# Eight-core conv, attention and MoE block: another static order for every engine's steps

## The diff under test

All hours of `TIMETABLE` are replaced. The set of steps, the work of each step, the number of buffers and every other line stay. With the hours change the order of each engine's steps and the PSUM bank of each TensorE step. The first lines of some entries (each entry has one hour for each group):

```diff
@@ -105,376 +105,376 @@
 TIMETABLE = """
-    hot: 1513
-    csum: 2330
-    eoff: 2143
-    zT: 2126 2471 3274 4310 6324 8569 9996 11343 13128 15279 16680 20182 20416 25576 28816 31224 33248 36313 39202
-    pos1: 2145
-    z: 1640 1984 2578 2824 5995 7798 9763 11021 12843 15039 16262 18858 19776 23484 24989 27504 30493 32384 35236
-    w1lo: 1977
-    zl: 1914 2378 2754 3996 6217 8261 9920 11267 13033 15196 16517 19023 20337 23924 26261 30375 31456 33574 36712
-    bi: 2818 3207 4060 4449 5238 6440 7872 8520
-    pos: 2440
-    ld: -1 570 798 1026 5249 6509 8438 10017 12090 14476 15221 16738 18386 21213 23619 26717 29044 31710 34183 37023
-    lp: 21244 21276 21584 21648 22423 32958 34117 37414 41996 44449 46720 49794 52389 55988 58379 61546 63316 65318
-    in0: 22738 24565 27200 29640 33663 36469 38464 41835 44399 47309 50509 53160 56266 58411 61598 64073 66461 69006
-    out0: 23229 25623 28611 30555 34149 36991 39674 42917 45266 48284 51963 53910 57516 59484 63013 65654 67161
-    comb: 25071 28548 30492 33265 37163 39912 41934 45880 47762 51502 53780 56865 59421 61822 65366 68446 69919
-    sto: 25368 28766 30627 33734 37351 40247 42102 46078 47949 51703 53920 56995 59583 62038 65602 68599 70077 72163
...
+    hot: 2065
+    csum: 3879
+    eoff: 3996
+    zT: 4770 5175 5705 6091 8831 9998 11648 13667 14824 17178 18152 19941 21561 23353 30014 32197 34306 37216 40568
+    pos1: 2975
+    z: 3315 4190 5145 5701 8280 9544 11378 13388 14493 16839 17788 19276 21239 23040 24000 28774 31688 34527 36967
+    w1lo: 3531
+    zl: 4112 5036 5624 6010 8706 9916 11545 13544 14716 17085 18004 19471 21432 23272 24265 30365 32714 34683 37768
+    bi: 4674 5182 6076 6518 7200 8345 9486 10081
+    pos: 3268
+    ld: -1 2392 2658 2924 7453 8570 10623 11944 13612 15125 16974 18240 19899 21691 23290 27924 30788 33585 36050
+    lp: 23634 23751 23850 23930 24145 34026 35227 38309 43737 45410 47756 50900 53653 56955 59837 62946 65079 67233
+    in0: 25408 27062 28797 31032 35016 37626 39766 43137 46020 48702 51879 54724 57810 60377 63467 66420 68898 71637
+    out0: 25687 27477 30108 31778 35533 38350 41015 44101 46880 49843 52726 55632 58404 61149 64730 68305 69699 72391
+    comb: 27678 29822 32043 34519 38608 40935 43315 47288 49200 53198 55552 58783 61395 63957 67293 70779 72768 74419
+    sto: 27890 29990 32192 34746 38779 41106 43464 47437 49389 53378 55755 59058 61544 64124 67474 70972 72943 74589
...
```

More of the change, by code:

```diff
@@ L117 @@
[L117 to L146, removed]
@@ new lines @@
+    q: 4941 5430 5999 7054 9020 10507 11819 14220 15541 17694 18779 20654 21779 25290 31435 34067 35735 38739 41408
+        44356 48398 49421 52047 55147 57885 60800 63541 66302 69352 73307 76155 77260
+    v: 4975 5346 5914 6918 9086 10540 11877 14135 15871 17557 18862 20841 21812 25323 31543 34599 36498 39531 42555
+        45743 48451 49678 53113 55255 58005 60908 63574 66335 70189 73617 76188 77486
+    s0: 5083 5523 6229 7465 9222 10881 12212 14732 16070 17828 19612 21469 23258 28871 31685 34326 35923 39357 42362
+        45279 48609 49586 52316 55897 58590 61587 63844 66513 69920 73701 76374 78086
@@ new lines @@
+    s1: 5201 5788 7088 7946 10287 11128 13355 15002 16653 18335 19961 22700 24926 29730 32487 34852 36953 40588 42659
+        46442 48995 50492 53523 56198 58944 62723 64987 66932 70314 73997 77007 78428
+    pT0: 6562 7582 8654 10102 11220 13447 15686 17022 18501 20200 22268 24401 29064 32217 34100 36202 40382 42780
+        43873 48776 50941 52928 56290 58271 61856 63659 66684 70407 74233 76702 78601 80477
+    pT1: 6609 7657 8712 10147 11350 13574 15731 17066 18581 20247 22365 24704 29155 32343 34145 36246 40427 42827
+        44007 48821 50986 52973 56335 58318 61901 63704 66728 70452 74278 76754 78646 80686
@@ new lines @@
+    pT2: 6691 7711 8788 10190 11394 13624 15774 17110 18631 20325 22408 24748 29198 32390 34188 36290 40471 42870
+        44054 48864 51029 53016 56379 58361 61944 63747 66788 70495 74322 76797 78690 80730
+    pT3: 6736 7785 8851 10233 11962 13723 15817 17198 18725 20388 22507 24873 29280 32433 34252 36333 40514 42914
+        44266 48907 51154 53059 56422 59194 61988 63790 67097 70538 74365 76840 78973 80773
+    o0: 6790 7839 8916 10379 12015 13799 15956 17251 18947 20453 22581 25176 29389 32792 34758 36583 40680 43023 44976
+        49087 51953 53277 56495 59248 62041 64267 67373 70648 74499 76894 79078 80827
@@ new lines @@
+    o1: 6813 7861 8939 10402 12038 13821 15978 17274 18969 20476 22604 25199 29411 32814 34781 36605 40702 43045 44998
+        49110 51976 53300 56518 59270 62064 64395 67396 70670 74521 76917 79257 80849
+    o2: 6832 7881 8959 10422 12058 13841 15998 17294 18989 20547 22623 25218 29431 32834 34800 36625 40722 43065 45018
+        49129 51995 53320 56538 59290 62121 64442 67416 70690 74541 76936 79277 80869
+    o3: 6885 7913 9053 10441 12180 14069 16017 17471 19008 20566 22667 25238 29450 32854 34820 36644 40742 43085 45037
+        49149 52015 53339 56557 59347 62140 64462 67435 70709 74560 76975 79297 80928
@@ new lines @@
+    oT: 7002 8038 9170 10625 12304 14253 16162 17641 19283 20688 22820 26816 29678 32994 34945 36841 40850 43235 45227
+        49280 52245 53451 56903 59526 62416 64935 67625 70859 74708 77100 79535 81136
+    onT: 7180 8297 9421 10834 13040 14519 16560 17933 19536 20926 23015 27402 29976 33232 35698 37236 41179 43434
+        45706 49548 52497 53694 57182 59799 62685 65195 67916 71134 74982 77449 79882 81445
+    proj: 7302 8420 9597 10973 13275 14653 16746 18073 19704 21048 23139 27758 30637 33434 35843 37864 41329 43620
+        45940 49764 52646 53843 57402 60042 62866 65761 68038 71336 75131 77737 80234 81595
@@ new lines @@
+    z2T: 8091 9314 11265 12833 14312 16050 17536 19041 20632 22560 24362 28447 31665 34232 36894 39071 42341 44429
+        47268 50585 53427 54798 58569 60780 63936 66605 68878 72296 76134 78554 80998 82753
+    fc10: 8196 9496 11437 12939 14418 16215 17727 19182 20740 22872 24603 28963 31942 34418 37096 39256 42454 44681
+        47409 50799 54035 55377 58682 61048 64092 66831 69385 72556 76272 78733 81188 83363
+    fc11: 8246 9546 11487 12989 14467 16265 17777 19232 20790 22922 24653 29013 31992 34468 37146 39306 42504 44731
+        47459 50849 54085 55427 58732 61098 64142 66881 69435 72606 76322 78783 81238 83413
@@ new lines @@
+    hT0: 9377 9677 12093 13492 14566 16516 19095 19493 21281 24193 24791 29111 32262 35145 37274 39449 43918 44857
+        47675 51073 54320 55796 58862 61313 64290 67151 69561 72848 77367 78891 81364 83647
+    hT1: 9459 9879 12142 13536 14614 16825 19144 19574 21432 24242 24835 29242 32306 35189 37318 39493 43962 44938
+        47719 51117 54364 55840 58906 61357 64357 67195 69605 72892 77411 78935 81408 83691
+    fc2: 9721 10677 12357 13861 14844 17313 19335 19784 21588 24446 25019 29483 32634 35376 37468 39841 44524 45070
+        48240 51426 54566 55989 59036 61679 64532 67467 70013 73094 77817 79100 81950 83850
@@ new lines @@
+    uT: 11538 12514 13776 15137 16497 18546 20368 21262 22983 25963 27838 30422 33514 36914 38514 41554 45372 46423
+        49181 52297 55878 57162 60122 62666 65415 68858 71416 73958 78872 80314 83181 84966
+    kv: 11667 12619 14018 15242 16602 18674 20496 21380 23088 26094 27969 30552 33646 37046 38688 41684 45616 46568
+        49332 52408 56147 57351 60232 62815 65546 69137 71548 74089 79026 80426 83312 85098
+    G: 12756 13215 15391 16377 18218 20116 21325 22451 24292 27167 29333 32579 35090 38216 40327 42968 46619 48535
+        50327 53372 58127 59578 60992 64037 66628 70592 73251 76466 80014 82385 84873 85802
@@ new lines @@
+    mixp0: 22644 43174 64334 86025
+    mixp1: 22792 43287 64415 86142
+    mixp2: 23219 43394 64691 86244
+    mixp3: 23491 43543 64895 86522
+    lp: 23634 23751 23850 23930 24145 34026 35227 38309 43737 45410 47756 50900 53653 56955 59837 62946 65079 67233
+        70273 74593 75632 76521 79494 83809 86680 86721 87187 87228 87269 87771 87812 90676
+    xnT: 25270 26868 28132 30717 34683 36933 38809 42639 45391 48431 51241 54136 56590 60175 62396 65841 67785 69901
+        73977 76562 78520 79995 83050 85782 87751 88135 90656 90929 91748 93159 94920 96531
@@ new lines @@
+    mv1: 2117 2728 3286 3474 7993 8957 10958 13104 14142 16591 17514 18840 20894 22038 23752 28423 31134 34109 36526
+        38768 41887 44344 47132 50304 53478 54684 57961 60628 63522 66398 68670 71861
+    pos1: 2975
+    z: 3315 4190 5145 5701 8280 9544 11378 13388 14493 16839 17788 19276 21239 23040 24000 28774 31688 34527 36967
+        39121 42128 44616 47522 50550 53867 55251 58266 60970 64113 66903 68924 72356
+    wcen: 4010
+    eb: 4764
+    keA: 5012 5421 5962 6995 9117 10810 11933 14230 15908 17590 19003 21013 21920 25358 30777 33028 35623 38222 41015
+        43568 46803 49148 51351 54542 57023 60262 62626 65355 67912 71813 75341 77639
@@ new lines @@
+    ve: 5085 6935 8068 9353 10611 13221 14856 16531 17910 19453 21376 22841 25406 29500 32903 34888 37136 40878 43157
```

(116 more changed lines are left out.)

499 lines of the change are left out of this document (175 added, 324 removed).

## The computation

```python
def _L0_conv_ref(x, ...):                    # windows of 7 x 7, shifted by 3, 8 heads
    y = _ln(x, ln1_w, ln1_b)
    ...
    attn = jnp.einsum('bhqd,bhkd->bhqk', q * scale, k)
    attn = attn + jnp.transpose(bias, (2, 0, 1))[None]
    attn = attn.reshape(Bn, NW, HEADS, WA, WA) + attn_mask[None, :, None]
    attn = jax.nn.softmax(attn, axis=-1).reshape(Bn * NW, HEADS, WA, WA)
    ...
    x = x + out
    z = _ln(x, ln2_w, ln2_b)
    h = jax.nn.gelu(z @ fc1_w.T + fc1_b, approximate=False)
    h = _ln(h, ln3_w, ln3_b)
    return x + (h @ fc2_w.T + fc2_b)

def _L1_attn_ref(x, ...):
    ...
    kv = jnp.einsum('bhnd,bhne->bhde', k, v) / HW     # over the whole image
    out = jnp.einsum('bhnd,bhde->bhne', q, kv)
    ...

def _L1_ffn_ref(x, ...):
    ...
    h = jax.nn.gelu(jnp.einsum('end,edh->enh', xe, W1) + b1[:, None, :], approximate=False)
    y = jnp.einsum('enh,ehd->end', h, W2) + b2[:, None, :]
    ...                                               # the two best experts, weighted

    x = _L0_conv_ref(x, ...)
    t = _to_tokens(x)
    t = t + _L1_attn_ref(_ln_t(t), ...)
    t = t + _L1_ffn_ref(_ln_t(t), ...)
```

## Where the time went without the edit

| | us |
|---|---|
| median of the runs | 1119.15 (1117.38 to 1119.27) |
| span of the profiled execution, slowest core (core 1) | 1118.4 |
| span of the fastest core | 1109.0 |
| busy: TensorE (PE) / VectorE (DVE) / ScalarE (ACT) / GpSimd (POOL) | 940.7 / 852.5 / 759.5 / 658.4 |
| mean granted TensorE clock of the slowest core | 0.915 |

### Profiler output for the unedited kernel

How to read it: one execution, slowest core, us unless ns; L and a number is a source line. 1 busy time by engine, 2 the same in 40 slices (tenths; PEclk the granted TensorE clock), 3 DMA queues, 4 the chain that set the end, 5 groups by cost and what they waited for, 6 DMA issues and landing times. The chain is left out here.

```text
span 1118.4 us, 29975 instructions; the slowest of 8 cores (1109.0 to 1118.4 us)
## 1 busy us (share of the span) xinstructions
PE 940.7 (84%) x9876; PEld 616.4 (55%) x9876; DVE 852.5 (76%) x3375; ACT 759.5 (68%) x1446; POOL 658.4 (59%) x1134
## 2 busy tenths in 40 slices
PE   5757777778788988898898888898988889999997
PEld 2536666666455655555565655555655555544443
DVE  3668988997988778877887898789788777666442
ACT  0325565656687777786777777887777877867764
POOL 1677855664676547655656566666655565456542
PEclk9668886877999998998998899998999989999999
DMA  7000000000020201111101111101111111212222
GB/s 166 16 1 9 6 9 1 13 5 5 7 62 9 60 15 37 38 38 38 35 13 31 42 35 38 39 9 35 38 38 37 36 31 35 63 37 67 68 67 69
DMA packets 31076, 39.10 MB, mean 35 GB/s; under 512 B 7364, under 2 KB 30404, under 8 KB 30660
## 3 DMA queue, kind: packets, MB, share of 16 engines
q1 hardware_dynamic: 30924, 37.19, 12.8%
HBM read 33.49 MB, written 3.69 MB: 33 GB/s over the span
## 5 line engine op out<-in xcount | busy, mean ns | idle before, releaser
L1753 ACT ACTIVATE ht<-ps,packed 128x392 f32<-128x392 f32 x512 | 270.6, 586 | 56.3 <-PE ps L1066 43.6
L1076 PE MATMUL ps<-ht,we 128*64 128x392 f32 x1024 | 199.0, 510 | 4.3 <-ACT ht L1753 2.6
L1066 PE MATMUL ps<-xs,we_hi 128*128 128x392 f16 x512 | 172.5, 337 | 15.3 <-DVE tt L1308 3.9
L1066 PE MATMUL ps<-xs,we_lo 128*128 128x392 f16 x512 | 171.5, 335 | 0.0
L1539 POOL TENSOR_TENSOR sc<-sc,mx 113x392 f32<-113x392 f32 x128 | 108.7, 859 | 49.9 <-DVE mx L1256 49.1
L1076 PEld LDWEIGHTS ps<-ht,we 128*64 128x64 f32 x1024 | 63.8, 137 | 79.5 <-issue 64.2
L1511 POOL TENSOR_TENSOR rs<-ve,cs 98x4 f32<-98x4 f32 x96 | 99.5, 1037 | 11.8 <-POOL ve L1505 0.2
L1439 DVE SCALAR_TENSOR_TENSOR yg<-ps,packed,gb 128x392 f32<-128x392 f32 x128 | 77.4, 616 | 33.7 <-PE ps L1076 19.2
L915 PE MATMUL ps<-cs,pr 113*98 113x113 f32 x512 | 75.5, 301 | 22.0 <-DVE sc L1251 11.3
L1066 PEld LDWEIGHTS ps<-xs,we_hi 128*128 128x128 f16 x512 | 51.4, 100 | 72.7 <-issue 19.1
L1505 POOL TENSOR_TENSOR ve<-mv,cs 98x4 f32<-98x4 f32 x96 | 21.4, 223 | 100.8 <-DVE mv L1209 100.4
(11 more groups left out here) (212 smaller groups left out, 2350.0 us busy)
## 6 DMA issues: line engine op xcount, KB each, us to landing
gb<-gates SPq DMA_DIRECT2D x128, 196.0 KB, 3.8
xg<-in_x SPq DMA_DIRECT2D x32, 98.0 KB
out_y<-yo SPq DMA_DIRECT2D x32, 98.0 KB
bias<-in_rel SPq DMA_DIRECT2D x1, 1200.5 KB, 12.9
bias<-in_w SPq DMA_DIRECT2D x2, 512.0 KB
packed<-in_wts SPq DMA_DIRECT2D x1, 871.5 KB, 7.3
gb<-in_amask SPq DMA_DIRECT2D x2, 300.1 KB
we<-in_w SPq DMA_DIRECT2D x1, 512.0 KB
```

The costliest lines, as they stand in the source:

```text
L1066: last = pe.matmul(bank(f"in{b}", g)[:, 0:GTOK], we1[half][:, 128 * b:128 * (b + 1)], xs[:, g.j % 2, :], start=(half == 0), stop=(half == 1))
L1076: last = pe.matmul(bank(f"out{p}", g)[C * e:C * (e + 1), 0:GTOK], we2[:, b, :], ht[:, b % 8, :], start=(h == 0), stop=(h == 1), skip_group ...
L1753: act.activation(ht[:, b % 8, :], bank(f"in{b}", g)[:, 0:GTOK], ACT.Gelu, bias=be1[:, b:b + 1], scale=1.0 / WSCALE).then_inc(S["h_ready"], 1)
```

## Forecast, written ahead of the run

The prediction took TensorE to bound the kernel, busy for 710 of 830 us in the middle, with unchanged work. From 1119 us it took 6 us for the start and 15 us for the middle: 1098 us, range 1068 to 1125 us.

## Timing with the edit

Run time went down by 2.3%.

The new order is faster: the ratio to the kernel before is 0.9768, with a 95% interval of 0.9739 to 0.9796. On 1118.9 us, the median of the kernel before with a fourth run, that is a gain of 26 us, or about 1093 us. Of the four runs, 1090.63, 1095.29, 1119.34 and 1121.62 us, the last two had one die at a clock of 0.805 to 0.835 and are left out of the ratio; with them the median is 1107.32 us. The profiled execution took 1090.63 us, its slowest core (core 3) 1088.9 us.

What follows compares the result with a forecast made beforehand.

Steps and rivals of the forecast that it cites:

- The step on the start: Start: bias copy about 9 us earlier, so first softmax about 8 us earlier, of which 6 us are kept as gain.
- The step on the middle: Middle 830 us: TensorE idles 120 us; the new order gains one eighth of it, 15 us, clock included.
- The step on the tail: Last 168 us: TensorE idles for 13 us; no gain was taken there.
- The other side: Front/back crossings: planned hours add 12 us idle, clock sinks, start gives nothing: 1132 us; slower by over 0.2% at 0.23.

## Review

### Why the prediction was right, and which of its steps missed

**The main cause of the gain.** TensorE's work is the same in both orders, 862 and 860 us at full clock. What the new order takes away is idle time (177 us down to 168 us) and, by the same account, twice as much in work at the half clock (148 us down to 112 us busy, at most 18 us of span). That is nearly all of the 28.5 us between the two profiled spans (medians of the cores). With the new order up to the first image's mix alone the kernel gained 0.9% (about 10 us), with the new order behind that point alone 1.6% (about 18 us). So roughly two thirds come from the stretches in which one image's front steps and another's back steps cross, and one third from the start. The shares are rough: the gains have intervals of 6 to 13 us and 12 to 24 us, and in the profiled executions the two parts shortened the median span by 7.6 and 15.4 us beside 28.5 us for both.

**What makes the clock fall.** Number the stretches between the first products of the images' mixes: stage 0 runs up to the first, stages 1 to 3 lie between them, and the tail is what follows the last. In stages 1 to 3 the old order has 8.3 waits of TensorE of 2.1 us or more on a core, and behind 7.4 of them the clock falls to the half within 6 us of the wait's start; the new order has 2.6 such waits, with a fall behind 2.5. Shorter waits cost the clock less often (1.5 to 2.1 us: 0.6 falls behind 3.5 waits in the old order, 3.1 behind 7.8 in the new one). In stage 2, where both orders do the same work (197 and 196 us), the span falls from 239.9 to 228.0 us: 6 us less idle and 11 us less busy at the half clock. That the wait itself brings the fall was shown at two places: with matrix products that nobody reads put into two such waits of the old order (2.4 and 2.7 us, left at 0.4 us), the clock did not fall within 6 us on any of the 8 cores, where it had fallen on all 8 without them. At the second of these places, products behind the wait instead of in it left a fall in 12 of 16 cases. The other waits were not tested in this way. The Trainium skill, "TensorE: Matmul & The Clock Gate", section "HAM oscillation — how this bites in real kernels", describes this in a matmul kernel that waits some 3 to 5 us for DMA in each turn of its loop: the wait throttles the clock and the next piece starts cold. This trace agrees, with a shorter wait on an engine: TensorE waited 2.69 us for VectorE's score addition and then had 1.2 GHz for 10.2 us.

How much the clock alone is worth stays open between bounds. The 18 us are an account of where TensorE's time went and count half of the busy time at the half clock. Cores of one execution, which run the same order, give a little less: in the old order's stage 3 the core with 19.1 us busy at the half clock took 238.9 us, the one with 8.2 us took 234.5 us, at the same idle time. That is 0.4 us for each microsecond; a line through the eight cores gives 0.2 in stage 0. So the 36 us less, 28 of them in stage 0, would be worth some 9 to 14 us (an estimate). With products put into one wait of that stage, 7 us less at the half clock came with a span 1.0 us shorter, which is within what two executions of the old order differ by there (235.6 and 236.9 us).

**The step on the start: its mechanism in part, its size by chance.** The prediction said that the copy of the bias can run about 9 us earlier, that the first softmax then starts about 8 us earlier, and that 6 us of this stay. The copy ran 11 us earlier (41.44 to 30.10 us). Its masking came 7 us earlier (50.52 to 43.57 us), but the first score addition only 1.35 us (54.27 to 52.92 us), and the first softmax exponential began later (61.41 before, 62.78 us after). The earlier masking ran on GpSimd ahead of the next token split. In front of the score addition VectorE had a normalisation that waited 3.05 us for that split and then took 5.10 us beside the next masking; the same four instructions took 0.98 us elsewhere in that start. The Trainium skill, "Advanced Engine Details and Errata", section "VectorE Performance Modes", has VectorE's second SBUF port as shared with GpSimd, so that GpSimd's instructions and those of VectorE that use both ports block each other. The stretched instruction fits that, and no run here isolates it. The start was still worth about 10 us, by another way. Up to the first mix TensorE's idle time did not fall (74.4 and 75.1 us), but it was busy at the half clock for 28 us less (90 down to 63 us). So in about the same 260 us the new order does 11 us more of its work (153 instead of 142 us at full clock), and the later stages have less to do.

**The step on the middle: the right direction and size, the wrong weight.** The prediction took one eighth of the 120 us of TensorE idle time, 15 us "clock included". Behind the first mix the measured gain is about 18 us, or 22 us without the loss in the tail. The idle time of the three crossing stages fell from 91 to 77 us; the clock, which got no term of its own, gave some 7 us more by the same account (58 down to 44 us busy at 1.2 GHz there). A forecast for such a change should name the clock as a term.

**The step on the tail missed.** It said that the tail gives nothing. It took 4 us more (135.1 to 139.2 us), and 16 instead of 10 us of TensorE idle time. With the old order put back behind the last mix, the tail took 133.8 us and the kernel was 3.3% faster than the one before instead of 2.3%. So this part of the new timetable is worse than the old one. In it VectorE waits 32.5 instead of 24.3 us for TensorE's projection and 15.0 instead of 9.7 us for the gates' transfers (medians of the cores); which of the two brings the other was not tested.

**The other side** was that planned hours would open waits at the crossings and sink the clock (1132 us: 1119 us, 12 us of idle time, and 1 us left for the clock, for which no row gave a price). The opposite happened at the crossings: the waits of 2.1 us or more went from 8.3 to 2.6 on a core, though those of 1.5 to 2.1 us went from 3.5 to 7.8. In the tail TensorE's idle time did grow.

The total, forecast as 21 us of gain, came out as 26 us, inside the range. Its two terms were each somewhat too small (6 us for the start against some 10 us, 15 us for the middle against some 22 us), and the loss in the tail, for which it had no term, made up for a part of that.

### What to carry to other kernels

When the work of an engine is fixed and only its order changes, cut both traces at the same points of the work and split each stretch into idle time, time at the half clock, and the rest; the last must be equal, and the first two are all an order can win. Look at the few long waits of TensorE before the many short ones, as they cost the wait and often the clock behind it. A new order is worth testing by parts: here its tail was worse than the old one, and the mix of both was the fastest, 3.3% below the kernel before.

### What was not expected of the hardware

Much of the clock's falling repeats from core to core. The same wait of the old order (2.7 us ahead of group 26's transposes, 2.8 us ahead of group 19's sums, 4.1 us ahead of group 4's gate transposes) had a fall behind it on 8 of 8 cores, while a wait of 1.7 us ahead of a transpose of tokens (at about 413 us) had one on none. TensorE was 86 to 89% busy in all these stages. Length alone does not decide: behind a wait of 2.5 us ahead of a later transpose (at about 446 us) the clock fell on 4 of 8 cores. Products put behind a wait mostly ran at the half clock themselves, at least in part: 16 of them took 3.43 us there, where 20 that lay in a wait took 2.36 us.
